# Turned one-hots and turned attributes kept in memory between the passes of a four-layer graph network

**Profile.** How to read it: one execution, slowest core, us unless ns; L and a number is a source line. 1 busy time by engine, 2 the same in 40 slices (tenths; PEclk the granted TensorE clock), 3 DMA queues, 4 the chain that set the end, 5 groups by cost and what they waited for, 6 DMA issues and landing times. The chain is left out here.

```text
span 22526.0 us, 508683 instructions
## 1 busy us (share of the span) xinstructions
PE 17815.8 (79%) x147623; PEld 14553.7 (65%) x147630; DVE 14545.5 (65%) x26063; ACT 10104.7 (45%) x18001; POOL 10570.0 (47%) x9351
## 2 busy tenths in 40 slices
PE   1211111138888899999999999999999989999998
PEld 1100000038888799999989986666666976666666
DVE  4766666645555566666666656666666468888887
ACT  0766666633333355545545543333333543333333
POOL 1777777743333233322222225555555445555554
PEclk9555555569999999999999999999999999999999
DMA  4222222222222233333333333333332642222222
GB/s 160 81 79 77 79 79 79 77 53 56 57 56 56 46 76 77 77 71 77 77 67 77 77 67 68 69 68 68 69 68 64 118 88 63 62 63 62 63 62 53
DMA packets 4586887, 1625.93 MB, mean 72 GB/s; under 512 B 4453008, under 2 KB 4511328, under 8 KB 4585904
## 3 DMA queue, kind: packets, MB, share of 16 engines
q1 hardware_dynamic: 4484162, 1398.20, 27.8%
q0 software_dynamic: 100000, 224.20, 2.9%
q10 hardware_dynamic: 2382, 0.35, 0.0%
HBM read 1301.29 MB, written 320.86 MB: 72 GB/s over the span
## 5 line engine op out<-in xcount | busy, mean ns | idle before, releaser
L1340 POOL TENSOR_TENSOR e_prod<-e_prod 128x640 f32<-128x640 f32 x1776 | 2596.6, 1462 | 2695.9 <-DVE e_prod L1257 2695.9
L603 POOL DMA_INDIRECT edge_rows<-rows,place x3125 | 3240.0, 1037 | 1225.9 <-issue 1188.4
L543 PE MATMUL counter_ps<-ones_b,ident_b 128*128 128x325 bf16 x3125 | 720.4, 414 | 3364.7 <-DVE ones_b L486 3300.6
L839 DVE TENSOR_TENSOR e_masked<-e_gps,e_rows 128x512 f32<-128x512 f32 x2664 | 1842.2, 692 | 1802.0 <-PE e_gps L811 1780.5
L811 PE MATMUL e_gps<-tab,e_ohT 128*128 x21312 | 2972.0, 282 | 2.6 <-ACT e_ohT L867 2.1
L1220 PE MATMUL e_w<-w,e_hT 49*128 49x320 f32 x14208 | 2888.0, 483 | 11.3 <-DVE e_prod L1257 11.2
L543 PEld LDWEIGHTS counter_ps<-ones_b,ident_b 128*128 128x128 bf16 x3125 | 399.6, 131 | 3686.1 <-DVE ones_b L486 3357.2
L867 ACT COPY e_ohT<-e_turn 128x512 f32<-128x512 f32 x2664 | 1560.9, 586 | 2605.3 <-PE e_turn L800 2605.3
L887 POOL TENSOR_TENSOR e_outer<-e_rows,e_msg 128x512 f32<-128x512 f32 x1332 | 1407.0, 1056 | 2772.9 <-DVE e_msg L847 2772.9
L824 PE MATMUL e_acc<-e_outer,e_ohlo 128*128 128x64 f32 (+1 forms) x21312 | 2676.2, 269 | 2.6 <-POOL e_outer L887 2.6
L811 PEld LDWEIGHTS e_gps<-tab,e_ohT 128*128 128x128 f32 x21312 | 2593.5, 192 | 21.6 <-issue 4.0
(11 more groups left out here) (263 smaller groups left out, 31403.5 us busy)
## 6 DMA issues: line engine op xcount, KB each, us to landing
e_rows<-edge_rows SPq DMA_DIRECT2D x2220, 304.0 KB
e_attrs<-edge_rows SPq DMA_DIRECT2D x888, 256.0 KB
e_rows<-edge_rows SPq DMA_DIRECT2D x444, 352.0 KB
e_rows<-edge_rows SPq DMA_DIRECT2D x444, 176.0 KB
attr_s<-in_edge_attr SPq DMA_DIRECT2D x125, 600.0 KB
edge_rows<-rows,place POOLq DMA_INDIRECT x3125
edge_rows<-pad SPq DMA_DIRECT2D x66, 560.0 KB, 16.4
edge_rows<-pad SPq DMA_DIRECT2D x325, 70.0 KB
```

Of the source, the lines that this page charges most:

```text
L603: pool.indirect_dma_start(K.rows_d, bass.IndirectOffsetOnAxis(place[:, s, k:k + 1], axis=0), rows[:, s, k, :], None).then_inc(scattered[s] ...
L839: v.tensor_tensor(masked[:, G.k % R2, h, :].rearrange("p (t f b) -> p t f b", t=4, f=F), gps[:, h, :].rearrange("p (t f b) -> p t f b", t= ...
L1340: nc.gpsimd.tensor_tensor(a[:, :, :, 0:half], a[:, :, :, 0:half], a[:, :, :, half:NQ], ALU.add).then_inc(halved, 1)
```

**Timings so far.**

| | before |
|---|---|
| median of 3 runs | 22534.13 us (22531.63 to 22538.02) |
| the profiled execution | 22527.81 us, span 22526.0 us |
| PE busy (span) | 17815.8 us (79%) |
| DVE busy (span) | 14545.5 us (65%) |
| ACT busy (span) | 10104.7 us (45%) |
| POOL busy (span) | 10570.0 us (47%) |
| e0, 6000 to 6500 us | PE 447.69, DVE 284.43, DMA share 0.24, 57 GB/s |
| e1, 8500 to 9000 us | PE 500.00, DVE 319.52, POOL 150.03, DMA share 0.35, 77 GB/s |
| e3, 12000 to 12500 us | PE 500.00, DVE 318.27, POOL 131.02, DMA share 0.35, 77 GB/s |
| e4, 15000 to 15500 us | PE 495.83, DVE 325.45, POOL 287.23, DMA share 0.32, 69 GB/s |
| e6, 20000 to 20500 us | PE 496.39, DVE 408.72, POOL 273.86, DMA share 0.30, 62 GB/s |

**Task.**

```python
# L0: message from (node features at dst, 8 edge attributes), summed per src
m = silu(einsum('ei,ej,ijh->eh', x[col], edge_attr_8, W_msg_tp) * c) @ W_msg_lin; agg = segment_sum(m, row)
# L1: twice
h = relu(((1 + eps) * x + segment_sum(x[src], dst)) @ wa + ba) @ wb + bb     # then log_softmax
# L2
deg = segment_sum(1, col) + 1; out = segment_sum((x @ W)[row] / sqrt(deg[row] * deg[col]), col) + ...
# L3: twice, weights of every edge from its 48 attributes
w = relu(edge_attr @ w1 + b1) @ w2 + b2            # 320 numbers per edge
msg = einsum('ei,eij->ej', x[dst], w[...]);  out = segment_mean(msg, src)    # and a vector part
```

**Change tried.** e0 also stores the turned one-hots of the targets (fp32, 512 KB per group), e1 those of the sources (narrowed to bf16 by GpSimd, 256 KB per group), e4 the turned attributes (256 KB per group). e2 and e3 load the bf16 ones, e4 and e6 the fp32 ones, and e6 the attributes too; they turn nothing. In e2 and e3 the table of node values is split into three bf16 parts whose sum is the fp32 value, and each gather is three bf16 matmuls that add up in PSUM. The order of words in a row changes, so that less of it is loaded.

```diff
-C_OHS, C_OHD = 64, 72
-C_LOS, C_LOD = 76, 108
+C_LOS, C_LOD = 64, 108
+C_OHS, C_OHD = 96, 104
...
+        self.turned_s = nc.dram_tensor("turned_sources", (P, NT * P // 2), F32, kind="Internal").ap()
+        self.turned_d = nc.dram_tensor("turned_targets", (P, NT * P), F32, kind="Internal").ap()
+        self.attr_d = nc.dram_tensor("turned_attributes", (P, NGR * BANK), F32, kind="Internal").ap()
...
-                nc.scalar.activation(lows[:, s, :, 4 * C_LOS:4 * C_LOS + 2 * P], far[:].rearrange("p k s n -> p k (s n)"),
-                                     ACT.Relu, scale=-1.0, bias=K.c("one"), saturate=False).then_inc(filled, 1)
+                for side, at in ((0, 4 * C_LOS), (1, 4 * C_LOD)):
+                    ins = nc.scalar.activation(lows[:, s, :, at:at + P], far[:, :, side, :], ACT.Relu, scale=-1.0,
+                                               bias=K.c("one"), saturate=False)
+                ins.then_inc(filled, 1)
@@ copy_pass (e1 with counts; e2, e3 without) @@
+    LAG = 1 if counts else 0
...
+        half = W.sb("half", [P, U, SB * P], BF16)
+        half_words = half[:].bitcast(F32)
+        ohT = W.sb("ohT", [P, R2, SB * P]) if counts else half
...
+                if not counts:
+                    sp.dma_start(half_words[:, k, :], K.turned_s[:, bass.ds(n * (SB * P // 2), SB * P // 2)]).then_inc(loaded[k], 16)
                 sp.dma_start(rows[:, k, :, :], rows_v[:, bass.ds(n * SB, SB), C0:ROW]).then_inc(loaded[k], 16)
+
+            def store(n, k):
+                done(sp, narrowed, n + 1)
+                sp.sem_inc(W.sp_go, 1)
+                sp.dma_start(K.turned_s[:, bass.ds(n * (SB * P // 2), SB * P // 2)], half_words[:, k, :]).then_inc(stored[k], 16)
...
-                done(pe, copied, G.n * 2 + h + 1)
+                if counts:
+                    done(pe, copied, G.n * 2 + h + 1)
+                elif h == 0:
+                    pe.wait_ge(loaded[G.k], G.use * LOADS + LOADS)
+                pe.sem_inc(W.pe_go, 1)
                 done(pe, masks, G.n * 2 + h - 1)
-                for t in range(4):
-                    ins = pe.matmul(gps[:, h, t * WS:(t + 1) * WS], ohT[:, G.k % R2, (h * 4 + t) * P:(h * 4 + t + 1) * P],
-                                    table[:, bass.ds(O.at["gather"][h * 4 + t], WS)], start=True, stop=True)
+                pe.sem_inc(W.pe_go, 1)
+                for t in range(h * 4, h * 4 + 4):
+                    to, at = gps[:, h, t % 4 * WS:(t % 4 + 1) * WS], bass.ds(O.at["gather"][t], WS)
+                    if counts:
+                        ins = pe.matmul(to, ohT[:, G.k % R2, t * P:(t + 1) * P], table[:, at], start=True, stop=True)
+                        continue
+                    for part in range(3):
+                        ins = pe.matmul(to, ohT[:, G.k, t * P:(t + 1) * P], table[:, part, at], start=part == 0, stop=part == 2)
                 ins.then_inc(gathered, 1)
...
-            run_groups(pe, [(0, lambda G: turn(G, 0)), (1, lambda G: gather(G, 0)), (1 + SLAG, lambda G: scatter(G, 0)),
-                            (0, lambda G: turn(G, 1)), (1, lambda G: gather(G, 1)), (1 + SLAG, lambda G: scatter(G, 1))])
+            turns = [[(0, lambda G, h=h: turn(G, h))] if counts else [] for h in range(2)]
+            run_groups(pe, turns[0] + [(LAG, lambda G: gather(G, 0)), (LAG + SLAG, lambda G: scatter(G, 0))]
+                       + turns[1] + [(LAG, lambda G: gather(G, 1)), (LAG + SLAG, lambda G: scatter(G, 1))])
...
+                run_groups(act, [(0, lambda G: copy_turned(G, 0)), (1, convert), (0, lambda G: copy_turned(G, 1))])
+            else:
+                run_groups(act, [(0, convert)])
...
+            def narrow(G):
+                done(pool, copied, G.n * 2 + 2)
+                pool.sem_inc(W.pool_go, 1)
+                if not (isinstance(G.n, int) and G.n < U):
+                    pool.wait_ge(stored[G.k], G.use * 16)
+                    pool.sem_inc(W.pool_go, 1)
+                nc.gpsimd.tensor_copy(half[:, G.k, :], ohT[:, G.k % R2, :]).then_inc(narrowed, 1)
+            run_groups(pool, ([(0, narrow)] if counts else []) + [(LAG, spread)])
@@ first_pass (e0) @@
+        ohT = W.sb("ohT", [P, U, SB * P])
...
+                sp.dma_start(K.turned_d[:, bass.ds(n * (SB * P), SB * P)], ohT[:, k, :]).then_inc(stored[k], 16)
...
-                done(act, gathered, G.n - R2 + 1)
-                nc.scalar.copy(ohT[:, G.k % R2, h * BANK:(h + 1) * BANK], turn_ps[:]).then_inc(copied, 1)
+                act.sem_inc(W.act_go, 1)
+                if h == 0 and not (isinstance(G.n, int) and G.n < U):
+                    act.wait_ge(stored[G.k], G.use * 16)
+                    act.sem_inc(W.act_go, 1)
+                nc.scalar.copy(ohT[:, G.k, h * BANK:(h + 1) * BANK], turn_ps[:]).then_inc(copied, 1)
@@ tensor_pass (e4; second=True is e6) @@
+    C0, C1 = C_ONE if second else C_LOS, C_OHD + HD
...
-                    done(sp, a_turned, n - U + 1)
+                    done(sp, hidden, n - U + 1)
...
-                sp.dma_start(attrs[:, k, :, :], rows_v[:, bass.ds(n * SB, SB), 0:AW]).then_inc(loaded[k], 16)
-                sp.dma_start(rows[:, k, :, :], rows_v[:, bass.ds(n * SB, SB), AW:ROW]).then_inc(loaded[k], 16)
+                if second:
+                    sp.dma_start(aT[:, k, :], K.attr_d[:, bass.ds(n * BANK, BANK)]).then_inc(loaded[k], 16)
+                else:
+                    sp.dma_start(attrs[:, k, :, :], rows_v[:, bass.ds(n * SB, SB), 0:AW]).then_inc(loaded[k], 16)
+                sp.dma_start(rows[:, k, :, :], rows_v[:, bass.ds(n * SB, SB), C0:C1]).then_inc(loaded[k], 16)
+                sp.dma_start(ohT[:, k, :], K.turned_d[:, bass.ds(n * (SB * P), SB * P)]).then_inc(loaded[k], 16)
...
+                sp.dma_start(K.attr_d[:, bass.ds(n * BANK, BANK)], aT[:, k, :]).then_inc(a_stored[k], 16)
...
+                    pe.wait_ge(loaded[G.k], G.use * 48 + 48)
                     pe.sem_inc(W.pe_go, 1)
                     done(pe, h_copied, G.n)
                 else:
-                    done(pe, copied, G.n * 2 + 1)
-                pe.sem_inc(W.pe_go, 1)
-                for t in range(4):
-                    ins = pe.matmul(misc[:, t * P:(t + 1) * P], lows[:, G.k, h * 4 + t, 4 * (C_LOD - AW):4 * (C_LOD - AW) + P], ident[:],
-                                    start=True, stop=True)
-                ins.then_inc(turned, 1)
-
-            def turn_attributes(G):
-                done(pe, copied, G.n * 2 + 2)
-                for i in range(NP):
-                    ins = pe.transpose(misc[:, i * P:(i + 1) * P], attrs[:, G.k, 2 * i:2 * i + 2, :].rearrange("p t c -> p (t c)"), K.c("ident"))
-                ins.then_inc(a_turned, 1)
-
-            def hide(G):
-                done(pe, a_copied, G.n + 1)
-                pe.matmul(misc[:], K.w1[:, fc, :], aT[:], start=True, stop=True).then_inc(hidden, 1)
+                    done(pe, a_copied, G.n + 1)
+                pe.matmul(misc[:], K.w1[:, fc, :], aT[:, G.k, :], start=True, stop=True).then_inc(hidden, 1)
...
-            run_groups(pe, [(0, lambda G: turn(G, 0)), weights_of(0), (1, lambda G: gather(G, 0)),
-                            (0, lambda G: turn(G, 1)), weights_of(1), (1 + SLAG, lambda G: scatter(G, 0)),
-                            (0, turn_attributes), weights_of(2), (1, lambda G: gather(G, 1)),
-                            (0, hide), weights_of(3), (1 + SLAG, lambda G: scatter(G, 1))])
+            attributes = [] if second else [(0, turn_attributes)]
+            run_groups(pe, attributes + [weights_of(0), (1, lambda G: gather(G, 0)), weights_of(1),
+                                         (1 + SLAG, lambda G: scatter(G, 0)), (0, hide), weights_of(2),
+                                         (1, lambda G: gather(G, 1)), weights_of(3), (1 + SLAG, lambda G: scatter(G, 1))])
...
-            run_groups(act, [(0, lambda G: copy_turned(G, 0)), (0, lambda G: copy_turned(G, 1)), (0, copy_attributes),
-                             (0, take_hidden), (4, convert)])
+                nc.scalar.copy(ohlo[:, G.k % R3, :, :], lows[:, G.k, :, 4 * (C_LOS - C0):4 * (C_LOS - C0) + P]).then_inc(converted, 1)
+            run_groups(act, ([] if second else [(0, copy_attributes)]) + [(0, take_hidden), (4, convert)])
...
+    def table_parts(self, a):
+
+        v, step = self.v, self.step
+
+        def part(i):
+            return self.K.parts[:, i, :].rearrange("p (g f b) -> p g f b", f=F, b=HS)
+        whole = a.rearrange("p (g b) f -> p g f b", b=HS)
+        rest = self.sq[:].rearrange("p (g b) f -> p g f b", b=HS)
+        step(v.tensor_copy(part(0), whole))
+        step(v.tensor_tensor(rest, whole, part(0), ALU.subtract))
+        step(v.tensor_copy(part(1), rest))
+        step(v.tensor_tensor(rest, rest, part(1), ALU.subtract))
+        step(v.tensor_copy(part(2), rest))
...
-        copy_pass(K, "e2", K.tab, K.acc)
+        copy_pass(K, "e2", K.parts, K.acc)
         K.end_phase()
         gin_second(K)
         K.end_phase()
```

(96 more changed lines are left out.)

28 lines of the change are left out of this document (17 added, 11 removed).

**Predicted.** TensorE was taken to set the pace from the first copying pass on. The terms summed as 22534 - 690 - 300 - 180 + 60 = 21424 us, predicted as 21,420 us, range 21,000 to 21,800.

**Outcome.** Faster: a run takes 2.5% less time than it did.

The changed kernel takes 21976.96 us (median of 8 runs, 21969.37 to 21983.05), the kernel before 22532.26 us (22519.58 to 22538.02): a ratio of 0.9754, 95% interval 0.9743 to 0.9764, 555 us less. The forecast of 21,420 us asked for twice that, and its range ended at 21,800 us.

A forecast was written before the change was run, and what follows sets the result against it.

The forecast's parts named there:

- The last pass, forecast 180 us faster: In e6, 1.48 us of TensorE's work goes per group; 444 x 0.4, say 180 us, the least sure term; full credit 600.
- the alternation: In e6, TensorE alternating with VectorE, all hidden-layer work in one gap, was put at 8.75 us per group, not 7.7.
- The two copying passes, forecast 690 us: In e2 and e3, a group falls from 4.03 to 3.25 us on TensorE: 888 x 0.78 = 690 us less.
- The price of the twelve bf16 matmuls per half group: In e2 and e3, twelve bf16 matmuls replace four fp32 ones, roughly 0.75 us with their wait, saving 2 x 0.13 us.
- The counting pass, forecast unchanged: In e1, the narrowing copy on GpSimd was taken to mostly hide; forecast change 0 us.
- The first tensor pass, forecast 300 us: In e4, two turns (0.84 us) go; matmul and contraction alternate, so 0.68 us is kept: 444 x 0.68 = 300 us.
- The added traffic, charged 40 us in the first pass: In e0, stores of 512 KB per group mostly hide; 40 us more for transfers that return late.
- 20 us for small work outside the passes: Splitting the tables and the split row fill were charged 20 us more.

The follow-up runs named there:

- e0: Not a run: the kernel's first pass; group 6.38 us in the kernel before and 6.38 us in the changed kernel.
- e1: Not a run: the counting pass, one of three copying passes; group 4.03 us in the kernel before, 4.22 us in the changed kernel.
- e4: Not a run: the first tensor pass; group 9.11 us in the kernel before, 8.57 us in the changed kernel.
- e2: Not a run: a copying pass that loads ready one-hots after the change; group 4.03 us in the kernel before, 3.50 us in the changed kernel.
- e3: Not a run: the other copying pass that loads ready one-hots after the change; group 4.03 us in the kernel before, 3.50 us in the changed kernel.
- e6: Not a run: the last pass, a tensor pass; group 9.14 us in the kernel before, 9.33 us in the changed kernel.

**Why the prediction was wrong in size and right in direction.**

The kernel was forecast to become 1,110 us faster and became 555 us faster. The direction and the main source were right: the measured gain comes mostly from the two copying passes that load ready one-hots. Their group of eight tiles fell from 4.03 to 3.50 us, 471 us in 888 groups; with the three copying passes put back as they were, the changed kernel took 22335.32 instead of 21976.96 us. The first tensor pass adds 240 us (9.11 to 8.57 us per group, by the trace alone), and two passes got slower by 84 us each.

Two causes stand behind the missing 555 us, each taken away by a run of its own. In the last pass a copy on VectorE ended only when the GpSimd instruction beside it ended: 307 us. In the three copying passes the change puts two semaphore increments in front of every gather (the matmuls that fetch node values) on TensorE's queue: 324 us. Added up they are 631 us, more than is missing; no run takes both away.

**The last pass, forecast 180 us faster, measured 84 us slower.** This is the largest miss, 264 us. The forecast reckoned that TensorE would alternate with a VectorE whose work stays at the 7.47 us per group of before, and put the group at 8.75 us. The step that failed is that VectorE's work stays: it rose to 8.07 us per group, because the 128x128 copy into the operand of the next contraction went from 0.60 to 1.30 us. The 0.60 us had been mostly a wait already, since the copy takes 0.22 us with no GpSimd instruction beside it. Next to GpSimd's spread of the messages (1.92 us) it ended 0.08 us after the spread, in 441 of 444 groups. With TensorE's turns gone the copy comes up 0.70 us into the spread, and no longer 1.34 us, and has more of it to sit out. The contraction waits for the copy, and TensorE's next weights wait for the contraction, because the weights have one pair of PSUM banks. With the copy written as a reduction over one element, which does the same move, it took 0.28 us during the same spread, the group fell from 9.33 to 8.66 us, and the kernel took 21669.66 us, 307 us less. That is a little below the 8.75 us forecast. The copy shrank by 1.02 us and the group by 0.67 us, so a copy that had kept its 0.60 us would, by this estimate, have cost nothing: the alternation was judged about rightly, and the lost gain was turned into a wait for GpSimd.

By the Trainium skill, GPSIMD Engine Reference, section Specifications, GpSimd's SBUF interfaces are shared with VectorE, with contention for VectorE instructions in a two-port mode or with two SBUF inputs. The Trainium skill, VectorE: DVE Perf Modes, section Mode 2×_2P, says that a copy may use both read ports and that a PSUM operand rules that out. The traces agree in three cases: the copy (1.30 us) and a maximum of two SBUF operands (1.37 us) ended with the spread, and a mask with one of its two operands in PSUM (0.61 us) did not wait. The fourth, the reduction (0.28 us), did not wait either; it has one SBUF input like the copy, and these two sections do not say whether it can use both ports. That the shared interface is the reason is the skill's account; the runs show the waits alone.

**The two copying passes, forecast 690 us, measured 471 us.** The price of the twelve bf16 matmuls per half group was right: forecast 0.75 us, in the trace 0.73 to 0.77 us. The step that failed is the time that the forecast gave everything else on TensorE's queue, which was nothing. Between the scatter (the matmuls that add the messages up) and the first gather of a group TensorE's sequencer reads the group's offsets in 0.85 us, and the change put two semaphore increments between that and the gather. The first gather of a group came 0.2 us late and one in six 0.8 us. The matmuls in front cover part of such work: in the counting pass, which still turns its one-hots, the two increments cost 0.13 us per group, in these two passes 0.30 us. Without the two increments the group took 3.20 us instead of 3.50, a little under the forecast 3.25, and the kernel 21652.58 us, 324 us less.

**The counting pass, forecast unchanged, measured 84 us slower.** The forecast held that the narrowing copy on GpSimd and the stores hide, and they do nearly completely; the increments it left out. The same two increments caused most of it: without them its group took 4.09 instead of 4.22 us, with narrowing and stores in place. The last 0.06 us to the 4.03 us of before stays open.

**The first tensor pass, forecast 300 us, measured 240 us.** The mechanism fits the trace, and its size was off by 0.14 us: each group loses 0.54 instead of 0.68 us. Weights behind a gather start 1.03 to 1.11 us after it, and less than 0.1 us after the contraction that they wait for. No run took this apart. From its first to its last spread the pass became 258 us shorter, which is nearer to the forecast.

**The added traffic, charged 40 us in the first pass, cost nothing.** The first pass stayed at 6.38 us per group while its memory traffic rose from 57 to 138 GB/s and its DMA share from 0.24 to 0.47. With 20 us for small work outside the passes, 60 us were charged; the measured time is 12 us below what the passes' own changes add up to. That is 72 us less than charged. The misses add up, in the order of these paragraphs: 264 + 219 + 84 + 60 - 72 = 555 us above the forecast.

**What to carry to other kernels.**

Before crediting work that goes from the busiest engine, look at the longest instruction of each other engine for its size: one that lasts far longer than others of its kind may be a wait in disguise (here 0.60 us for a copy of 0.22 us), and it can grow when the rest gets faster (here to 1.30 us). Count the busiest engine's own queue as well: register reads and semaphore instructions cost less while more matmuls in front cover them (here 0.13 against 0.30 us per group). On VectorE, the same move beside a long GpSimd instruction is worth trying as another operation: here a reduction passed where a copy and a maximum were held.

**What the runs showed of the hardware that was not expected.**

- A VectorE copy of 128x128 fp32 words took 0.22 us with GpSimd idle and 1.30 us beside a GpSimd instruction of 1.92 us, which it outlasted by 0.08 us; a maximum of two SBUF operands (1.37 us) outlasted it by 0.15 us. The same data as a reduction took 0.28 us. GpSimd's instruction took 1.92 to 1.93 us in all three.
- Reading a group's offsets into registers took TensorE's sequencer 0.845 us at the median (min, median and max in ns):

```profile
L709 PEldq TENSOR_LOAD <-e_offs x143: 835/845/857, 11999.9 to 12496.7; - x143
```

- Two semaphore increments per half group were worth 324 us in the 1,332 groups of three passes, 0.24 us per group.
- With the maximum in the last pass TensorE was busy 445.87 of 500 us and its granted clock 0.95, a mixture of its two levels (1.2 and 2.4 GHz); in the changed kernel, busy 446.80 us, it was 1.00. The kernel became 184 us slower, 0.41 us per group of that pass. Loops that ran at 2.4 GHz throughout took 9.41 us per group against 9.35 us in the changed kernel, loops with a stretch at 1.2 GHz 9.87 us: most of the loss is the clock's. Why it fell in one of two kernels so alike was not found.
